# A recommendation head with its id, row-number, image and category loads split by tile, and with 16 instead of 8 last-column rows fetched by SyncE

### What is the reference?

```python
def _forward(item_id, item_mm, likes, views, item_seq, item_emb, cate_emb, ...):
    like_feat = cate_emb[likes]
    view_feat = cate_emb[views]
    id_feat = item_emb[item_id]                      # table of 91718 x 128
    y = item_mm @ mm_w + mm_b
    img_feat = gelu(layernorm(y) * ln_g + ln_b)
    seq_emb = item_emb[item_seq]                     # [16384, 50, 128]
    mask = item_seq == 0
    seq_emb = where(mask[..., None], 0.0, seq_emb)
    cnt = clip(sum(~mask, axis=1, keepdims=True), 1.0)
    hist_feat = seq_emb.sum(1) / cnt
    x = stack([user_feat, like_feat, view_feat, id_feat, img_feat, hist_feat], axis=1)
    ...                                              # graph attention over the 6 nodes, ELU,
    ...                                              # squeeze-excite gate, 15 bilinear pairs,
    ...                                              # MLP 2688 -> 512 -> 256 -> 1, sigmoid
    return out.squeeze(-1)
```

### What was edited?

The four small loads of SyncE are issued for one tile at a time, each into its own slot and with a semaphore for each slot, instead of for two tiles at once: ids and row numbers of tile n+2 at the head of pass n, image rows and categories of tile n+1 at its end. `sp_off_taken` is raised ahead of the image and category loads. SP_ROWS goes from 8 to 16: SyncE fetches 16 rows of the last history column and ScalarE's queue 112 (ACT_BATCHES[2] has 16 rows instead of 24). The layouts of `row_no` and `cates_sb` have the slot outermost. The GpSimd program is the same.

```diff
--- before.py
+++ after.py
@@ -18,7 +18,7 @@
 LATE_FROM = 2
 SLOTS = 2
 BATCH = 32
-SP_ROWS = 8
+SP_ROWS = 16
 LN_EPS = BN_EPS = 1e-5
 
 
@@ -84,14 +84,14 @@
 
         ids_raw = sb("ids_raw", [P, SLOTS, L + 1], int32)
         ids_use = sb("ids_use", [P, SLOTS, L], int32)
-        row_no = sb("row_no", [1, 2, SLOTS, P], int32)
+        row_no = sb("row_no", [1, SLOTS, 2, P], int32)
         row_off = sb("row_off", [1, SLOTS, 2, P], int32)
         col_pad = sb("col_pad", [1, P])
         is_pad = sb("is_pad", [P, SLOTS, L])
         count = sb("count", [P, SLOTS, 1])
         inv_count = sb("inv_count", [P, SLOTS, 1])
         mm_sb = sb("mm_sb", [P, SLOTS, D])
-        cates_sb = sb("cates_sb", [CATES, 2, SLOTS, P], int32)
+        cates_sb = sb("cates_sb", [CATES, SLOTS, 2, P], int32)
         rows = sb("rows", [P, SLOTS, L + 1, D])
 
 
@@ -152,10 +152,10 @@
         ps_sc = ps_hp[:, REAL * D:REAL * D + REAL * SC]
 
 
-        ids_loaded = sem("ids_loaded")
-        mm_loaded = sem("mm_loaded")
-        cates_loaded = sem("cates_loaded")
-        row_no_loaded = sem("row_no_loaded")
+        ids_loaded = [sem(f"ids_loaded{j}") for j in range(SLOTS)]
+        mm_loaded = [sem(f"mm_loaded{j}") for j in range(SLOTS)]
+        cates_loaded = [sem(f"cates_loaded{j}") for j in range(SLOTS)]
+        row_no_loaded = [sem(f"row_no_loaded{j}") for j in range(SLOTS)]
         item_rows_landed = [[sem(f"item_rows_landed{j}_{q}") for q in range(P // BATCH)] for j in range(SLOTS)]
         act_rows_landed = [[sem(f"act_rows_landed{j}_{q}") for q in range(len(ACT_BATCHES))] for j in range(SLOTS)]
         sp_rows_landed = [sem(f"sp_rows_landed{j}") for j in range(SLOTS)]
@@ -300,22 +300,19 @@
 
         @block.sync
         def _(sp):
-            def load_ids(row):
-                sp.dma_start(ids_raw[:], ids[bass.ds(row, SLOTS * P), :].rearrange("(j p) l -> p j l", p=P)
-                             ).then_inc(ids_loaded, 16)
-
-            def load_row_no(row):
-                sp.dma_start(row_no[:].rearrange("o c j p -> o c (j p)"),
-                             ids[bass.ds(row, SLOTS * P), 0:L + 1:L].rearrange("r c -> c r").unsqueeze(0),
-                             allow_slow_non_contiguous=True).then_inc(row_no_loaded, 16)
-
-            def load_mm(row):
-                sp.dma_start(mm_sb[:], item_mm[bass.ds(row, SLOTS * P), :].rearrange("(j p) d -> p j d", p=P)
-                             ).then_inc(mm_loaded, 16)
-
-            def load_cates(row):
-                sp.dma_start(cates_sb[:].rearrange("c k j p -> c k (j p)"),
-                             cates[:, bass.ds(row, SLOTS * P)].partition_broadcast(CATES)).then_inc(cates_loaded, 16)
+            def load_ids(row, j):
+                sp.dma_start(ids_raw[:, j, :], ids[bass.ds(row, P), :]).then_inc(ids_loaded[j], 16)
+
+            def load_mm(row, j):
+                sp.dma_start(mm_sb[:, j, :], item_mm[bass.ds(row, P), :]).then_inc(mm_loaded[j], 16)
+
+            def load_cates(row, j):
+                sp.dma_start(cates_sb[:, j, :, :],
+                             cates[:, bass.ds(row, P)].partition_broadcast(CATES)).then_inc(cates_loaded[j], 16)
+
+            def load_row_no(row, j):
+                sp.dma_start(row_no[0:1, j, :, :], ids[bass.ds(row, P), 0:L + 1:L].rearrange("p c -> c p").unsqueeze(0),
+                             allow_slow_non_contiguous=True).then_inc(row_no_loaded[j], 16)
 
             item_bytes = [mix[:, j, 3, 0, :].bitcast(mybir.dt.uint8) for j in range(SLOTS)]
             col_bytes = [rows[:, j, L - 1, :].bitcast(mybir.dt.uint8) for j in range(SLOTS)]
@@ -349,29 +346,32 @@
 
             def tile(i, j, first, last):
 
-                sp.wait_ge(ids_ready, value(sp, SLOTS * i + j + 1))
+                n = value(sp, SLOTS * i + j + 1)
+                row = value(sp, (SLOTS * (i + 1) + j) * P)
+                sp.wait_ge(ids_ready, n)
                 sp.sem_inc(loads_begun, 1)
-                if j == SLOTS - 1 and not last:
-                    row = value(sp, SLOTS * (i + 1) * P)
-                    load_ids(row)
-                    load_row_no(row)
+                if not last:
+                    load_ids(row, j)
+                    load_row_no(row, j)
                 load_item_rows(j)
-                if j == 0 and not opening(i):
-                    taken, row = value(sp, SLOTS * i), value(sp, SLOTS * i * P)
-                    sp.wait_ge(mmT_ready, taken)
-                    sp.sem_inc(loads_begun, 1)
-                    load_mm(row)
-                    sp.wait_ge(onehot_ready, taken)
-                    sp.sem_inc(loads_begun, 1)
-                    load_cates(row)
                 if not opening(i):
                     load_col_rows(j)
                 sp.sem_inc(sp_off_taken, 1)
-
-            load_ids(0)
-            load_row_no(0)
-            load_mm(0)
-            load_cates(0)
+                if not first and not (last and j == SLOTS - 1):
+                    before, after = value(sp, SLOTS * i + j), value(sp, (SLOTS * i + j + 1) * P)
+                    sp.wait_ge(mmT_ready, before)
+                    sp.sem_inc(loads_begun, 1)
+                    load_mm(after, 1 - j)
+                    sp.wait_ge(onehot_ready, before)
+                    sp.sem_inc(loads_begun, 1)
+                    load_cates(after, 1 - j)
+
+            for j in range(SLOTS):
+                load_ids(j * P, j)
+                load_row_no(j * P, j)
+            for j in range(SLOTS):
+                load_mm(j * P, j)
+                load_cates(j * P, j)
 
             over_tiles(sp, tile)
             sp.wait_ge(outT_ready, 1)
@@ -540,16 +540,16 @@
             def make_ids(n, count_loaded, j, sp_taken=None, act_taken=None):
 
 
-                dve.wait_ge(ids_loaded, count_loaded)
+                dve.wait_ge(ids_loaded[j], count_loaded)
                 nc.vector.tensor_scalar(is_pad[:, j, :], ids_raw[:, j, 1:L + 1], 0.0, None, ALU.is_equal
                                         ).then_inc(pad_known, 1)
-                dve.wait_ge(row_no_loaded, count_loaded)
+                dve.wait_ge(row_no_loaded[j], count_loaded)
                 if sp_taken is not None:
                     dve.wait_ge(sp_off_taken, sp_taken)
                 if act_taken is not None:
                     dve.wait_ge(act_off_taken, act_taken)
-                nc.vector.tensor_scalar(row_off[0:1, j, 0, :], row_no[0:1, 0, j, :], float(4 * D), None, ALU.mult)
-                nc.vector.tensor_scalar(col_pad[:], row_no[0:1, 1, j, :], 0.0, float(ZERO_ROW * 4 * D), ALU.is_equal,
+                nc.vector.tensor_scalar(row_off[0:1, j, 0, :], row_no[0:1, j, 0, :], float(4 * D), None, ALU.mult)
+                nc.vector.tensor_scalar(col_pad[:], row_no[0:1, j, 1, :], 0.0, float(ZERO_ROW * 4 * D), ALU.is_equal,
                                         ALU.mult).then_inc(col_pad_known, 1)
                 dve.wait_ge(pad_known, n)
                 nc.vector.tensor_reduce(count[:, j, :], is_pad[:, j, :], AX.X, ALU.add, negate=True
@@ -557,7 +557,7 @@
                 nc.vector.scalar_tensor_tensor(ids_use[:, j, :], is_pad[:, j, :], float(ZERO_ROW),
                                                ids_raw[:, j, 1:L + 1], ALU.mult, ALU.add)
                 dve.wait_ge(col_pad_known, n)
-                nc.vector.scalar_tensor_tensor(row_off[0:1, j, 1, :], row_no[0:1, 1, j, :], float(4 * D), col_pad[:],
+                nc.vector.scalar_tensor_tensor(row_off[0:1, j, 1, :], row_no[0:1, j, 1, :], float(4 * D), col_pad[:],
                                                ALU.mult, ALU.add)
                 dve.wait_ge(pad_counted, n)
                 nc.vector.tensor_scalar(count[:, j, :], count[:, j, :], float(L), 1.0, ALU.add, ALU.max
@@ -611,9 +611,9 @@
 
                 dve.wait_ge(y_ready, n)
                 nc.vector.bn_stats(ln_stats[:], ps_y).then_inc(stats_ready, 1)
-                dve.wait_ge(cates_loaded, loaded)
+                dve.wait_ge(cates_loaded[j], loaded)
                 dve.wait_ge(stats_ready, n)
-                nc.vector.tensor_scalar(onehot[:], cates_sb[:, :, j, :], cate_no[:, 0:1], None, ALU.is_equal
+                nc.vector.tensor_scalar(onehot[:], cates_sb[:, j, :, :], cate_no[:, 0:1], None, ALU.is_equal
                                         ).then_inc(onehot_ready, 1)
                 nc.vector.bn_aggr(ln_mv[:], ln_stats[:]).then_inc(meanvar_ready, 1)
                 dve.wait_ge(meanvar_ready, n)
@@ -760,7 +760,7 @@
 
 
             def transpose_image_rows(i, j):
-                pe.wait_ge(mm_loaded, value(pe, 16 * (i + 1)))
+                pe.wait_ge(mm_loaded[j], value(pe, 16 * (i + 1)))
                 nc.tensor.transpose(ps_x[:, 0:P], mm_sb[:, j, :], ident[:]).then_inc(mmT_ready, 1)
 
             def project_image(i, j):
```

### What does the profiler show before the change?

How to read it: one execution, slowest core, us unless ns; L and a number is a source line. 1 busy time by engine, 2 the same in 40 slices (tenths; PEclk the granted TensorE clock), 3 DMA queues, 4 the chain that set the end, 5 groups by cost and what they waited for, 6 DMA issues and landing times.

```text
span 7925.0 us, 115373 instructions
## 1 busy us (share of the span) xinstructions
PE 4819.7 (61%) x14593; PEld 2647.1 (33%) x14593; DVE 4739.2 (60%) x5654; ACT 1705.9 (22%) x2819; POOL 5942.0 (75%) x6281
## 2 busy tenths in 40 slices
PE   3566656666566656665666665665566566656666
PEld 2333333333333333333333333333333333333333
DVE  4666556655665566655665566556655666566655
ACT  1222222222222222222222222222222222222222
POOL 7777777777777777777777777777777777777775
PEclk9777777777777777777777777777777777777777
DMA  3222222222222222222222222222222222222221
GB/s 92 57 58 58 57 58 57 58 58 57 58 57 57 57 57 57 57 57 57 56 58 58 57 58 57 57 57 57 58 58 57 57 57 57 57 57 57 58 56 40
DMA packets 343471, 456.69 MB, mean 58 GB/s; under 512 B 186443, under 2 KB 239190, under 8 KB 342646
## 3 DMA queue, kind: packets, MB, share of 16 engines
q0 software_dynamic: 200768, 411.57, 22.5%
q1 hardware_dynamic: 104752, 22.36, 2.0%
q10 hardware_dynamic: 37126, 15.96, 1.1%
HBM read 449.28 MB, written 0.07 MB: 57 GB/s over the span
## 4 chain that ended last, share of the span: by engine, by line
POOL 74%; issue 25%; PE 0%; DVE 0%; POOLq 0%; DMA 0%; ACT 0%; SPq 0%; DVEq 0%
POOL rows L390 74%; PE ps_h L796 0%; DVE rows L631 0%; DVE ps_gs L692 0%; DMA row_no<-in_ids 0%; POOLq L255 0%; DVE mix L685 0%; DMA rows<-in_item_emb,ids_use 0%; POOLq L397 0%; DVE hist_sum L651 0%; PE ps_gs L815 0%; POOLq L396 0%; PE ps_gs L833 0%; ACT L415 0%; POOLq L48 0%
## 5 line engine op out<-in xcount | busy, mean ns | idle before, releaser
L390 POOL DMA_INDIRECT rows<-in_item_emb,ids_use x6274 | 5941.2, 947 | 1922.6 <-issue 1914.2
L796 PE MATMUL ps_h<-w_sb,pairT 128*128 128x512 f32 x3840 | 2032.2, 673 | 7.2
L631 DVE TENSOR_REDUCE rows<-rows 128x128 f32<-128x5376 f32 x128 | 1168.3, 9128 | 764.3 <-DMA rows<-in_item_emb,ids_use 764.3
L796 PEld LDWEIGHTS ps_h<-w_sb,pairT 128*128 128x128 f32 x3840 | 781.6, 218 | 958.2 <-issue 845.1
L796 PE MATMUL ps_h<-w_sb,gT 128*128 128x512 f32 x1536 | 1019.4, 801 | 113.7 <-ACT gT L520 113.7
L821 PE MATMUL ps_x<-ident,mix 128*128 128x128 f32 x128 | 60.8, 475 | 1600.6 <-DVE mix L654 1600.6
L692 DVE TENSOR_REDUCE ps_gs<-mix 128x768 f32<-128x4608 f32 x128 | 1028.1, 8032 | 4.4
L833 PE MATMUL ps_gs<-ident,g 128*128 128x128 f32 x768 | 197.0, 429 | 713.3 <-DVE g L704 702.6
L821 PEld LDWEIGHTS ps_x<-ident,mix 128*128 128x128 f32 x128 | 23.3, 182 | 1612.5 <-DVE mix L654 1612.5
L755 PE MATMUL ps_hp<-gnn_sb,xT 128*128 128x128 f32 x1280 | 464.1, 464 | 116.8 <-ACT xT L467 70.8
L685 DVE TENSOR_TENSOR mix<-att,ps_hp 128x3840 f32<-128x3840 f32 x128 | 531.6, 4153 | 4.4
(11 more groups left out here) (109 smaller groups left out, 5119.4 us busy)
## 6 DMA issues: line engine op xcount, KB each, us to landing
mix<-in_item_emb SPq DMA_DIRECT2D x16384, 0.5 KB
rows<-in_item_emb ACTq DMA_DIRECT2D x15120, 0.5 KB
rows<-in_item_emb,ids_use POOLq DMA_INDIRECT x6274
rows<-in_item_emb SPq DMA_DIRECT2D x1008, 0.5 KB
mm_sb<-in_item_mm SPq DMA_DIRECT2D x64, 128.0 KB
w_sb<-in_mlp_w ACTq DMA_DIRECT2D x1, 5376.0 KB, 26.1
ids_raw<-in_ids SPq DMA_DIRECT2D x64, 51.0 KB
cates_sb<-in_cates SPq DMA_DIRECT2D x64, 22.0 KB
```

What stands on the lines that cost most here:

```text
L390: return nc.gpsimd.indirect_dma_start(out=dst, out_offset=None, in_=item_emb, in_offset=bass.IndirectOffsetOnAxis(ap=ids_use[:, j, column: ...
L631: nc.vector.tensor_reduce(rows[:, j, L, :], rows[:, j, 0:FIRST_ROWS, :].rearrange("p l d -> p d l"), AX.X, ALU.add).then_inc(rows_a_summed, 1)
L796: return nc.tensor.matmul(ps_h1[:], lhsT, w1_sb[:, k, :], start=False, stop=stop)
```

### What were the times without the change?

| | us |
|---|---|
| three executions | 7926.02, 7926.43, 7927.31 |
| median | 7926.43 |
| the profiled execution | 7927.31 |
| its span | 7925.0 |
| span over 128 tiles | 61.9 |
| GpSimd (POOL) gathers L390, x6274 | 5941.2 busy, 947 ns each |
| idle of GpSimd ahead of them, "issue" | 1914.2 |
| idle of GpSimd ahead of them, waiting for VectorE (L566) | 8.4 |
| chain that ended last | POOL 74%, issue 25%, all else 0% |
| VectorE / TensorE / ScalarE busy | 4739.2 / 4819.7 / 1705.9 |
| TensorE idle ahead of the history transpose (L821), x128 | 1600.6 |

### What did the forecast say?

GpSimd's gathers were taken to bound the kernel; SyncE's added 4.4 us a pass against 4.0 of slack gave about 50 us of lag, some 45 absorbed, about 5 reaching the end: 7932 us, range 7923 to 7980.

### What happened to the run time?

Slower: a run takes 0.73% more time than it did.

The kernel after takes 7984.07 us (median; 7980.57 to 7987.94) against 7926.95 us before in the same series (7926.02 to 7927.81): a ratio of 1.0073, 95% interval 1.0059 to 1.0086, so 57 us slower. The profiled execution took 7979.51 us, its span 7977.2 us, 52.2 us more than the span of before.

A forecast was written before the change was run, and what follows sets the result against it.

The forecast's parts named there:

- GpSimd bounds the kernel: GpSimd: 49 gathers a tile at about 1.25 us fill the 61.9 us period, so ScalarE's saving cannot shorten the span.
- 4.0 us of slack a pass: SyncE's queue before the change: waits of 501.8 us in 126 passes, 4.0 us a pass.
- The change adds 4.4 us a pass: SyncE's queue: added rows, offset reads and small loads sum to 4.4 us against 4.0 of slack, 0.4 behind a tile.
- the forecast's 3.1: SyncE's queue, per pass: 8 more rows add 2.6 us and reading their 8 offsets into registers about 0.5 us.
- its 1.3: SyncE's queue: small loads every pass instead of every second add 1.3 us a pass, allowing for a smaller row-number load.
- The lag over 126 passes: SyncE's queue: falling behind by 0.4 us a tile makes about 50 us over 126 passes.
- About 45 us of the lag are swallowed: Item rows ahead of TensorE: of 50 us of lag some 45 are absorbed, about 5 us reach the end.
- a lead of the item rows of 33 us: SyncE's item rows: issued by 4146.2 and wanted about 4180, so 33 us of lag is absorbed first.
- 12.5 us of idle time of TensorE: TensorE ahead of L821: idles another 12.5 us a tile, which also absorbs lag.
- The way to the other side: SyncE's queue: 0.3 us more a pass gives 90 us of lag, 45 come through, about 7972 us; slower had chance 0.40.
- the dearer split loads: SyncE's small loads: a longer issue once split, one possible reason for a pass costing 0.3 us more than summed.
- the slower row rate: SyncE's row issues: slower than about 0.33 us a row, the other possible reason for 0.3 us more a pass.

The follow-up runs named there:

- The kernel with these two slow reads: The kernel after with SyncE fetching 15 last-column rows instead of 16 (SP_ROWS 15): 8254.96 us, ratio 1.0397 to the kernel before.

### Why was the prediction wrong: the right mechanism, with the overrun mis-sized?

The forecast was 7932 us, within 7923 to 7980, most likely no change; measured were 7984.07 us, 0.73% slower and above the whole range. The main cause of the loss is that SyncE's queue, which issues 128 item rows, 16 last-column rows and now four small loads for every tile, needs 61.97 us a pass (its issues for one tile), where GpSimd's gathers need 61.27 us a tile. Before, a pass took the same 61.27 us with 3.98 us of waiting in it. Over 128 tiles the queue falls 92.0 us behind where it was before; 39.8 us of that are absorbed, and 52.2 us lengthen the profiled span (57 us in the medians). With only the loads split the ratio was 0.9993, with only the 16 rows 1.0002, and with both, but one of the 16 rows not fetched, 1.0005. With both and 24 rows a pass took 65.04 us and the span grew by 436.4 us.

- **GpSimd bounds the kernel and the change leaves it alone; nothing is gained from ScalarE's 8 rows fewer.** Right for the kernel before; the period of 61.9 us that the gathers were said to fill is span over tiles, and a tile in the middle takes 61.27 us. After, the gathers cost 946 ns each against 947, and nothing was gained from ScalarE's fewer rows; but GpSimd no longer bounds the kernel.
- **SyncE's queue has 4.0 us of slack a pass.** Right: 501.8 us of waits in 126 passes. With only the loads split 304.0 us of them are left, with only the 16 rows 139.3, and with both none.
- **The change adds 4.4 us a pass, so the queue falls behind by 0.4 us a tile.** This is the step that failed. The change adds 4.68 us: a pass takes 61.97 us now and held 57.29 us of work before (61.27 less 3.98). The overrun is 0.70 us, not 0.4. Taken alone, the 8 rows with their offsets cost 2.88 us of the waits, less than the forecast's 3.1, and the split loads 1.57 us, more than its 1.3. The forecast had allowed for a cheaper row-number load, but a load of half the size is hardly issued faster: it takes 0.72 us for one tile and took 0.73 us for two, the id load 0.36 and 0.40. The two errors nearly cancel: together 4.45 us, where 4.4 were forecast. The other 0.23 us come only when both halves are there, and the forecast had no term for them. They are seen in part in the issuing of the 128 item rows, 48.5 us against 48.3 before, 48.3 with the loads alone and 48.2 with the 16 rows alone; no run isolates the reason. An error of 6% in the sum became one of 75% in the difference.
- **The lag over 126 passes is about 50 us.** Wrong by the same step, and by one that was left out: it is 92 us. In the opening tiles, where the forecast counted nothing, the queue already falls back 10 us (item rows of pass 4 start at 185.7 us instead of 175.5). With the loads split alone it is 5.7 us behind there and has made it up by pass 6; in the kernel after no slack is left to do so. The rest comes at about 0.7 us a pass: at pass 121 the lag is 95.1 us (7437.0 instead of 7341.9).
- **About 45 us of the lag are swallowed.** Right in kind, a little high: 38 to 40 us, in three kernels with lags from 47 to 475 us that share the split loads (the one with one row not fetched, the one after, the one with 24 rows); about 3 us of them come from an earlier opening and not from a lead. The forecast added a lead of the item rows of 33 us to 12.5 us of idle time of TensorE; part of that idle time remains (3.7 us a tile late in the run), since VectorE starts to wait for last-column rows before it is used up.
- **The way to the other side: 0.3 us more a pass brings a lag of 90 us, 45 us of it come through, about 7972 us.** In kind this is what happened (0.70 us, 92 us, 52 us), and slower was given a chance of 0.40. Of the two reasons that it named, the dearer split loads are there (0.27 us), but the cheaper rows nearly take them back; the slower row rate is seen only in the 0.2 us of the 128 item rows. Its 90 us of lag come close to the measured 92 partly by luck, since 10 us of those arise in the opening. Its 7972 us, and the upper end of 7980, were still below what was measured. The sum and the slack were equal to within the error of the sum, and the overrun is multiplied by 126, so the size of the lag was not known well enough for a main case of no change.

The 52.2 us of the span are found again at GpSimd and behind it. Its last gather starts at 7889.9 us instead of 7864.4, 25.5 us later: it waited 47.6 us for ids instead of 8.4, and its gathers with their issue took 13.7 us less in all. From there to the end it takes 26.7 us longer, because SyncE's rows of the last tile are late too. VectorE's last history sum and the step behind it, after first, before second (start us, us, what, idle ahead):

```profile
7919.55 2.08 DVE L651 TENSOR_REDUCE hist_sum<-rows 128x128 f32<-128x1152 f32 x1 [1.36 <-DMA rows<-in_item_emb]
7921.67 0.29 DVE L654 TENSOR_SCALAR mix<-hist_sum,inv_count 128x128 f32<-128x128 f32 x1
...
7867.34 2.08 DVE L651 TENSOR_REDUCE hist_sum<-rows 128x128 f32<-128x1152 f32 x1
7869.46 0.29 DVE L654 TENSOR_SCALAR mix<-hist_sum,inv_count 128x128 f32<-128x128 f32 x1
```

VectorE's last history sum starts 52.2 us later, and what releases it after is a plain row load of SyncE, not a gather: SyncE issues its last row at 7918.1 us, ScalarE had issued its own last one by 7885.8 us.

The Trainium skill says in "DMA: Bandwidth & Descriptors", section "Issuing engines are not separate DMA queues", that issuing from several engines at once saves only the sequencers' time for starting DMAs, usually small beside the DMA itself. For a single DMA the trace agrees: a row of 0.5 KB is issued every 0.33 us, and the last one lands and releases VectorE some 1.4 us after its issue began (7918.1 to 7919.55). But the rows' transfers overlap and their issuing on one queue does not: with 144 rows and four loads a tile, the time of issuing is what bounds this kernel.

### What carries over to other kernels?

A queue that only issues DMAs shows no busy time, so read its fill from its waits: time per pass of the pacing engine less the waits per pass. Once what a change adds comes near those waits, treat the size of the overrun as unknown, multiply its whole range of error by the number of passes, and only then take off the lead (how much earlier than needed the queue's work is done), which is used up once. Two changes that are each free alone (ratios 0.9993 and 1.0002 here) can cost 0.7% together, so try them together before they are called free.

### What did the runs show of the hardware?

The time of reading row offsets into SyncE's registers grew evenly with their number, 8, 16 and 24 from an even start. Its reads (duration ns min/median/max; the minimum is a last-column read, the median one of 32 offsets) in the kernel before, the one after and the one with 24 rows:

```profile
L330 SPq TENSOR_LOAD <-row_off x638: 778/2123/2821, 9.1 to 7819.5; - x160
...
L327 SPq TENSOR_LOAD <-row_off x638: 1226/2126/2913, 10.4 to 7911.5; - x160
...
L327 SPq TENSOR_LOAD <-row_off x638: 1672/2127/2969, 10.3 to 8294.1; - x160
```

That is 56 ns an offset on about 0.33 us, which also gives the 2.12 us of the reads of 32. The Trainium skill gives a floor of about 0.6 us for such a load ("DMA: Bandwidth & Descriptors", section "Latency and other measured facts"); the shortest read here, 0.778 us, is above it, and the straight line through the three would cross 0.6 us at five offsets, which no run tried.

With a start at an odd offset the read of 15 offsets took about 3.3 us where that of 16 from an even start takes 1.23 us, and ScalarE's read of 32 took 7.1 us where it took 2.1. An odd number of offsets alone cost little: ScalarE's read of 17 from an even start took 1.53 us where 16 took 1.29. The kernel with these two slow reads is 3.97% slower than before, where the kernel after is 0.73% slower. Whether it is the odd start itself, or another property of those places, was not separated.

A load that fills half as many bytes of the same number of partitions is issued in nearly the same time (0.36 and 0.40 us for the ids, 0.36 and 0.41 us for the image rows): on a full queue, loads for two tiles at once are nearly half the price a tile.
